# Expert tokens scattered in three parts by place, chunks and results moved by plain transfers, results fetched by place

## The diff under test

The kernel places the picks of groups 0 to 1, 2 to 4 and 5 to 6 as three separate lists, with 35, 49 and 35 chunks. When the places of one list are known, GpSimd scatters the normed rows from SBUF to those places of a DRAM array that was cleared beforehand, during the first edge pass. SyncE then loads whole chunks with plain transfers into eight buffers and stores each chunk's results plainly. GpSimd fetches each pick's result by its place, in the three parts, and VectorE adds the groups, five of them between the chunks. The token numbers with their one-hots are gone, the expert loop is unrolled (119 chunks), and ScalarE runs the exponentials of the group before ahead of a group's norms. The diff is cut to its core; most removed lines, which the code above shows, are left out.

```diff
-EXP_TURN = 4
-EXP_CHUNKS = -(-(PICKS + N_EXP - 1) // EXP_TURN) * EXP_TURN
+PART_GROUPS = (2, 3, 2)
+PARTS = len(PART_GROUPS)
+PART_FROM = [sum(PART_GROUPS[:j]) for j in range(PARTS + 1)]
+PART_BLOCKS = [TBLK * n for n in PART_GROUPS]
+PART_CAP = [TOP_K * n + N_EXP - 1 for n in PART_BLOCKS]
+CAP_AT = [sum(PART_CAP[:j]) for j in range(PARTS + 1)]
+EXP_CHUNKS = CAP_AT[PARTS]
+EXP_LOAD = 8
+XC_BUFS = 8
+YC_BUFS = 4
+CLEAR_CHUNKS = 7
+CLEARS = EXP_CHUNKS // CLEAR_CHUNKS
+CLEAR_GAP = 20
+COMBINE_FROM = (54, 61, 101, 109, 116)
...
+            sp.wait_ge(zeros_set, 1)
+            pieces = [(j, at) for j in range(PARTS) for at in range(0, PART_CAP[j], CLEAR_CHUNKS)]
+            for n, (j, at) in enumerate(pieces):
+                sp.wait_ge(added, LIST_ENTRIES + CLEAR_GAP * (n + 1))
+                sp.dma_start(blocked(xc_dram[j][at * P:(at + CLEAR_CHUNKS) * P, :]),
+                             zeros[:, :].unsqueeze(1).to_broadcast([P, CLEAR_CHUNKS, D])).then_inc(cleared, 16)
...
+
+            def part_of(m):
+                j = [j for j in range(PARTS) if m >= CAP_AT[j]][-1]
+                return j, slice((m - CAP_AT[j]) * P, (m - CAP_AT[j] + 1) * P)
+
+            def load_chunk(m):
+                if m in CAP_AT:
+                    j = CAP_AT.index(m)
+                    sp.wait_ge(sent[j], 16 * TOP_K * PART_BLOCKS[j])
+                if m >= XC_BUFS:
+                    sp.wait_ge(t1_done, m - XC_BUFS + 1)
+                j, chunk_rows = part_of(m)
+                sp.dma_start(xc[:, m % XC_BUFS, :], xc_dram[j][chunk_rows, :]).then_inc(xc_in[m % XC_BUFS], 16)
+
+            def store_chunk(m):
+                sp.wait_ge(y_ready, m + 1)
+                j, chunk_rows = part_of(m)
+                sp.dma_start(y_dram[j][chunk_rows, :], yc[:, m % YC_BUFS, :]).then_inc(y_stored[m % YC_BUFS], 16)
+
+            sp.wait_ge(h_free, TGRP - 1)
+            sp.wait_ge(x1_ready, TGRP)
             for e in range(N_EXP):
...
+                sp.dma_start(b2_sb[:, e, :], b2[e, :].partition_broadcast(P)).then_inc(bias_loaded, 16)
+            stored, out_groups = 0, 0
+            for m in range(EXP_CHUNKS):
+                load_chunk(m)
+                if m >= XC_BUFS + 3:
+                    store_chunk(stored)
+                    stored += 1
+                if out_groups < len(COMBINE_FROM) and m - XC_BUFS >= COMBINE_FROM[out_groups] + TBLK + 1:
+                    sp.wait_ge(grp_done, out_groups + 1)
+                    store(out_groups)
+                    out_groups += 1
...
+            def send(j):
+                first, blocks = TBLK * PART_FROM[j], PART_BLOCKS[j]
+                pool.wait_ge(places_ready, j + 1)
+                if j == 0:
+                    pool.wait_ge(cleared, 16 * CLEARS)
+                for r in range(TOP_K):
+                    for b in range(blocks):
+                        c = pick_column(first + b, r)
+                        pool.indirect_dma_start(xc_dram[j], bass.IndirectOffsetOnAxis(ap=places[:, c:c + 1], axis=0),
+                                                rows[:, first + b, D:2 * D], None).then_inc(sent[j], 16)
+
+            def fetch(j):
+                first, blocks = TBLK * PART_FROM[j], PART_BLOCKS[j]
+                for slot in range(YC_BUFS):
+                    pool.wait_ge(y_stored[slot], 16 * len(range(slot, CAP_AT[j + 1], YC_BUFS)))
+                for g in range(PART_FROM[j], PART_FROM[j + 1]):
+                    for t in range(g * TBLK, (g + 1) * TBLK):
+                        for r in range(TOP_K):
+                            c = pick_column(t, r)
+                            pool.indirect_dma_start(y_room(t, r), None, y_dram[j],
+                                                    bass.IndirectOffsetOnAxis(ap=places[:, c:c + 1], axis=0)).then_inc(y_in[g], 16)
+
+            for j in range(PARTS):
+                send(j)
+            pool.wait_ge(sent[0], 16 * TOP_K * PART_BLOCKS[0])
+            pool.wait_ge(sent[1], 16 * TOP_K * PART_BLOCKS[1])
+            fetch(0)
+            pool.wait_ge(sent[2], 16 * TOP_K * PART_BLOCKS[2])
+            pool.wait_ge(grp_done, PART_FROM[1])
+            fetch(1)
+            pool.wait_ge(grp_done, PART_FROM[1])
+            fetch(2)
...
                 stds(g)
-                norms(g)
                 if g:
                     exps(g - 1)
+                norms(g)
                 copy_xt(g)
...
+            def gelu_of(m, e):
+                par = m % 2
                 act.wait_ge(l1_done, m + 1)
-                if not early:
+                if m >= 2:
                     act.wait_ge(l2_done, m - 1)
                 for f in range(2):
                     act.activation(hidT[:, par, f * P:(f + 1) * P], bank[2 + par][:, f * P:(f + 1) * P], ACT.Gelu,
...
+                                   bias=b1_all[:, ds(e, 1), f]).then_inc(gelu_done, 1)
+
             act.wait_ge(twice_ready, 1)
...
+            act.wait_ge(ct_ready, PARTS)
+            for m in range(EXP_CHUNKS):
+                if m % EXP_LOAD == 0:
+                    e = chunk_experts(m)
+                gelu_of(m, e[m % EXP_LOAD])
+                if m % 2 == 0 and m // 2 < BLOCKS:
+                    base(m // 2)
...
+            def count_picks(j):
+                mask, _ = masks(j)
+                width = TOP_K * PART_BLOCKS[j]
+                step(v.tensor_tensor(mask, expert_f[:, place_columns(j)].unsqueeze(1).to_broadcast([P, N_EXP, width]),
+                                     iota8_f[:, :].unsqueeze(2).to_broadcast([P, N_EXP, width]), ALU.is_equal))
+                v.tensor_reduce(c8[:, 0, 0:N_EXP], mask, AX.X, ALU.add).then_inc(pcounts_ready, 1)
+
+            def place_picks(j):
+                mask, scan = masks(j)
+                columns = place_columns(j)
+                dve.wait_ge(ptotals_done, j + 1)
...
+                for e in range(N_EXP):
+                    last = v.tensor_tensor_scan(scan[:, e, :], mask[:, e, :], mask[:, e, :], c8[:, 3, e:e + 1],
+                                                ALU.add, ALU.max)
+                step(last)
+                step(v.tensor_tensor(scan, scan, mask, ALU.mult))
+                step(v.tensor_reduce(pick_pos[:, columns], scan.rearrange("p e c -> p c e"), AX.X, ALU.add))
+                step(v.tensor_scalar(places[:, columns], pick_pos[:, columns], -1.0, None, ALU.add))
+                v.sem_inc(places_ready, 1)
+
+            def chunk_table(j):
+                cap = PART_CAP[j]
+                at_chunk = cmp_chunk.rearrange("p (m e) -> p m e", e=N_EXP)
...
+            part_of_last = {PART_FROM[j + 1] - 1: j for j in range(PARTS)}
+            step(v.memset(exp_row[:, EXP_CHUNKS:EXP_CHUNKS + EXP_LOAD], 0))
             products_of(0)
             diffs(0)
             products_of(1)
             diffs(1)
+            counted = None
             for g in range(TGRP):
                 norm(g)
+                if counted is not None:
+                    place_picks(counted)
+                    chunk_table(counted)
+                    counted = None
                 if g + 2 < TGRP:
                     products_of(g + 2)
-                scale(g)
                 if g:
                     less_peak(g - 1)
+                scale(g)
                 if g + 2 < TGRP:
                     diffs(g + 2)
                 if g:
                     shares(g - 1)
+                    counted = part_of_last.get(g - 1)
+                    if counted is not None:
+                        count_picks(counted)
             dve.wait_ge(coef_ready, TGRP)
             v.tensor_scalar(twice[:, :], rstd[:, :], 1.0, None, ALU.add).then_inc(twice_ready, 1)
             less_peak(TGRP - 1)
             shares(TGRP - 1)
...
+            count_picks(PARTS - 1)
+            place_picks(PARTS - 1)
+            chunk_table(PARTS - 1)
+
+            def expert_turn(m, e):
+                par = m % 2
+                if m < EXP_CHUNKS:
+                    if m >= 2:
+                        dve.wait_ge(l1_done, m - 1)
+                    v.tensor_copy(w1_cur[:, par, :], w1_sb[:, ds(e[m], 1), :, :].rearrange("p a k f -> p (a k f)"))\
+                        .then_inc(w1_ready, 1)
+                    dve.wait_ge(t1_done, m + 1)
+                    v.tensor_copy(xcT[:, par, :], bank[par][:, 0:D]).then_inc(xcT_ready, 1)
+                n = m - 3
+                if n >= 0:
+                    slot = n % YC_BUFS
+                    dve.wait_ge(l2_done, n + 1)
+                    if n >= YC_BUFS:
+                        dve.wait_ge(y_stored[slot], 16 * (n // YC_BUFS))
+                    v.tensor_tensor(yc[:, slot, :], bank[6 + n % 2][:, 0:D],
+                                    b2_sb[:, ds(e[n], 1), :].rearrange("p a d -> p (a d)"), ALU.add).then_inc(y_ready, 1)
+
+            def combine(g, j):
+                t = g * TBLK + j
+                if j == 0:
+                    dve.wait_ge(y_in[g], 16 * TOP_K * TBLK)
```

(215 more changed lines are left out.)

192 lines of the change are left out of this document (16 added, 176 removed).

## What the kernel has to compute

```python
def reference(x, src, dst, ...):
    edge_index = jnp.stack([src, dst])                    # 106250 edges
    x = x + _L0_gnn_ref(_layernorm(x, axis=-1), edge_index, ...)   # tanh of an edge sum
    x = x + _L0_ffn_ref(_layernorm(x, axis=-1)[None], ...)[0]
    return x

def _moe(tokens, router_w, w1, b1, w2, b2):
    probs = softmax(tokens @ router_w.T)
    rw, re = top_k(probs, 2)
    rw = rw / max(rw.sum(-1), 1e-12)
    combine = zeros((N, E)).at[arange(N)[:, None], re].set(rw)
    out = tokens
    for e in range(8):
        h = gelu(tokens @ w1[e] + b1[e])                   # w1, w2: 8 x 256 x 256
        out = out + combine[:, e:e + 1] * (h @ w2[e] + b2[e])
    return out
```

## Baseline

| what | value |
|---|---|
| time, median of 3 runs (lowest, highest) | 2843.45 us (2841.16, 2846.1) |
| the profiled execution: its time, its span | 2851.16 us, 2849.2 us |
| mean granted TensorE clock | 0.879 |
| TensorE busy | 2119.9 us (74%) |
| VectorE busy | 2125.3 us (75%) |
| ScalarE busy | 746.6 us (26%) |
| GpSimd busy | 1845.5 us (65%) |
| HBM read, written | 271.58 MB, 39.84 MB |

### Its profile

One profiled execution on the slowest core, in us unless ns is written; L12 is line 12 of the kernel. 1 busy time (PEld: TensorE's weight loads), 2 busy tenths in 40 slices (PEclk: granted clock), 3 DMA queues, 4 the chain that ended last, 5 costly groups with the idle time before them and its releaser, 6 DMA issues.

```text
span 2849.2 us, 44067 instructions
## 1 busy us (share of the span) xinstructions
PE 2119.9 (74%) x6238; PEld 1039.1 (36%) x6239; DVE 2125.3 (75%) x5760; ACT 746.6 (26%) x2117; POOL 1845.5 (65%) x1908
## 2 busy tenths in 40 slices
PE   0767777677777777739999999999999955577870
PEld 0533433333444444312222222222222224266660
DVE  7678877776777777688888888888888877754446
ACT  9811111000000000023333333333333356133330
POOL 0167777777777777767777777777777720067770
PEclk9977667877988899869999999999999975589995
DMA  3133333353333333343333333333333362023338
GB/s 112 65 105 102 102 101 104 103 165 104 105 105 104 104 105 104 104 144 105 104 104 105 105 104 104 105 105 104 104 105 104 104 195 91 28 83 99 100 99 286
DMA packets 159746, 312.12 MB, mean 110 GB/s; under 512 B 36870, under 2 KB 99273, under 8 KB 159689
## 3 DMA queue, kind: packets, MB, share of 16 engines
q0 software_dynamic: 90240, 246.54, 29.5%
q1 hardware_dynamic: 69449, 65.01, 7.0%
HBM read 271.58 MB, written 39.84 MB: 109 GB/s over the span
## 4 chain that ended last, share of the span: by engine, by line
POOL 33%; DMA 23%; issue 18%; PE 8%; DVE 5%; ACT 4%; ACTq 3%; POOLq 1%; DVEq 1%; SPq 0%
POOL ring L464 32%; DMA ring<-h_rows,stage 10%; DMA ring<-xw_rows,stage 8%; PE ps L1391 4%; DMA ring<-x_rows,stage 4%; PE ps L1508 2%; ACTq L613 2%; ACT stage L607 1%; ACT rows L695 1%; DMA ring<-pick_rows 1%; PE ps L1497 1%; DVE rows L1305 1%; ACT ring L626 1%; PE ps L1517 1%; DVE big L1103 1%
## 5 line engine op out<-in xcount | busy, mean ns | idle before, releaser
L1391 PE MATMUL ps<-ring,onehot 128*128 x3712 | 1676.0, 565 | 420.9 <-ACTq L628 233.8
L949 DVE TENSOR_TENSOR rows<-rows,ps 128x257 f32 (+1 forms) x1856 | 1029.6, 555 | 464.6 <-PE ps L1391 442.1
L1391 PEld LDWEIGHTS ps<-ring,onehot 128*128 128x128 f32 x3712 | 670.0, 211 | 1414.9 <-issue 1385.0
L464 POOL DMA_INDIRECT ring<-xw_rows,stage x832 | 802.8, 965 | 264.0 <-issue 226.4
L464 POOL DMA_INDIRECT ring<-h_rows,stage x832 | 802.5, 965 | 258.5 <-issue 227.7
L936 DVE TENSOR_SCALAR onehot<-iota_row,erow,nblk 128x128 f32<-128x128 f32 x1888 | 692.7, 369 | 2.4 <-issue 2.0
L626 ACT ACTIVATE ring<-ring 128x256 f32<-128x256 f32 x832 | 346.4, 416 | 674.2 <-DMA ring<-h_rows,stage 674.2
L607 ACT COPY stage<-idx_i 128x8 int32 (+1 forms) x208 | 40.8, 197 | 925.8 <-DMA ring<-xw_rows,stage 629.8
L488 POOL DMA_INDIRECT ring<-x_rows,stage x108 | 108.9, 1009 | 232.0 <-ACT stage L726 206.4
L817 DVE TENSOR_TENSOR big<-big 128x256 f32<-128x256 f32 x448 | 170.1, 421 | 3.8
L506 POOL DMA_INDIRECT pick_rows<-ring,stage x108 | 107.7, 997 | 35.4 <-issue 27.1
(11 more groups left out here) (189 smaller groups left out, 1240.9 us busy)
## 6 DMA issues: line engine op xcount, KB each, us to landing
ring<-xw_rows,stage POOLq DMA_INDIRECT x832, 2.8
ring<-h_rows,stage POOLq DMA_INDIRECT x832, 2.7
ring<-pick_rows SPq DMA_DIRECT2D x14, 896.0 KB, 8.6
xw_rows<-rows SPq DMA_DIRECT2D x7, 896.0 KB, 4.1
h_rows<-rows SPq DMA_DIRECT2D x7, 896.0 KB, 4.2
x_rows<-rows SPq DMA_DIRECT2D x7, 896.0 KB, 4.0
rows<-in_x SPq DMA_DIRECT2D x6, 896.0 KB, 10.5
ring<-in_x SPq DMA_DIRECT2D x7, 768.0 KB, 6.8
```

The costliest lines, as they stand in the source:

```text
L464: pool.indirect_dma_start(ring[:, (slot + 1) % TURN, 0:D], None, table, bass.IndirectOffsetOnAxis(ap=stage[:, h, c:c + 1], axis=0))\
L949: v.tensor_tensor(row, row, bank[(GROUP * h + c) % ACC_BUFS][:, 0:width], ALU.add).then_inc(added, 1)
L1391: mm(bank[s % ACC_BUFS][:, 0:width], onehot[:, h, c, :], ring[:, ds(chunks[c] % TURN, 1), 0:width].rearrange("p a d -> p (a d)"), start=Tr ...
```

## On the chip

Faster: a run takes 3.3% less time than it did.

The changed kernel takes 2751.39 us (median of 4 runs, 2745.14 to 2753.97) where the kernel before, beside it, takes 2844.45 us (median of 4 runs): the ratio is 0.9669, with a 95% interval of 0.9654 to 0.9684. That is 93 us less. The profiled execution has a span of 2750.7 us, against 2849.2 us; the spans differ by more than the medians, as the execution of the kernel before that was profiled took 2851.16 us, 6.7 us over its median.

What follows compares the result with a forecast made beforehand. TensorE was taken to bound the expert loop: start near 2455 us, 262 us for 119 chunks plus 8 us low clock ends near 2725 us; 58 us more gives a 2783 us span, 6 us less 2778 us, between 2752 and 2812.

Steps and rivals of the forecast that it cites:

- The first chunk is multiplied near 2455 us: Start of the experts: chunks begin near 2455 us in place of about 2502 us, after the last choice at 2443.8 us.
- the 10 us estimated for placing the last part: Between the last expert choice and the first chunk: only the last part remains to be placed, estimated at 10 us.
- The new order, exponentials ahead of norms, about pays for placing the first two parts: In the groups: moving the exponentials ahead of the norms should about offset placing the first two parts.
- The first 70 scatters run while the later groups are normed: Before the experts: the first 70 scatters run on GpSimd, idle there, while later groups are still normed.
- GpSimd limits the old loop, TensorE the new one: Expert loop: two indirect transfers per chunk on GpSimd set 2.64 us a chunk; without them TensorE bounds it.
- A chunk takes 2.2 us, and the low clock costs 8 us: 270 us for 119 chunks: Expert loop: 2.2 us a chunk with waits and combining, 262 us for 119, plus 8 us low clock at the start.
- The 2.09 us that the prediction started from: Expert loop: TensorE's time per chunk at full clock, from 110.91 us busy for 741 matmuls, 14 a chunk.
- The sum: Whole kernel: chunks end near 2725 us, the span near 2783 us, and the time is 2778 us.
- 28 fetches, landing, adds and store take 58 us: After the chunks: 28 fetches at 1.3 us, a landing, seven blocks' adds and the last store, 58 us against 62.
- The time is 6 us shorter than the span, as in the run before: Whole kernel: measured time lies 6 us under the profiled span of 2783 us, as in an earlier run.
- Clearing the 15.6 MB of chunk rows in the first edge pass costs nothing: First gather pass, where GpSimd issues: clearing 15.6 MB was counted as nothing.
- The rival: Expert loop: 238 SyncE transfers each holding the queue 2.06 us, 4.1 us a chunk, about 3005 us; slower given 0.06.

## Review

### Why the prediction was right in direction and too slow by 27 us

The forecast was 2778 us, with a range of 2752 to 2812; 2751.39 us is just below it. The measured gain has two main causes, one of 40 us in the chunk loop and one of 52 us ahead of it.

In the chunk loop of the kernel before, GpSimd issued two indirect transfers for every chunk, and TensorE waited for them. With only the results' scatters taken out of that kernel, and each chunk's results stored plainly by SyncE, it took 2779.93 us in place of 2846.05, and TensorE was busy for 193.00 of 193 us. In the changed kernel the chunk stage fell from 280.1 to 240.5 us.

Ahead of the chunks, the kernel before placed all picks at once, and VectorE was the engine that worked: for 53.15 of 58 us, most of it on 98 pairs of one-hots, while GpSimd was busy for 0.75 us. This is the window of that stretch, and these are the groups of the one-hots:

```profile
2444.00:2502.00 58.00, 28.02 (x104) 11.24 (x104) 53.15 (x244) 0.28 (x2) 0.75 (x1) 0.50 0.00 0
```

```profile
L1230 DVE TENSOR_SCALAR ring<-iota_h,big,idx_i 128x128 bf16<-128x128 f16 x98 | 30.5, 311 | 0.0
...
L1229 DVE TENSOR_SCALAR ring<-iota_h,big 128x108 bf16<-128x108 f16 x98 | 24.1, 246 | 1.2 <-PE ps L1486 1.0
```

Scatters by place have taken over the work of the one-hots, and those of the first part run while later groups are normed. The 61.5 us between the last choice and the first chunk became 9.4. With every scatter put behind the last placing, they were 46.3 us, and the changed kernel took 2795.26 us in place of 2751.39. So about 37 of the 52 us come from scattering beside the groups, and the other 15 from what replaced the one-hots; no run took the one-hots alone out of the kernel before.

- **The first chunk is multiplied near 2455 us.** It was, at 2456.9 us, and the 10 us estimated for placing the last part were 9.4. But the moment came out by luck, as the next step failed and two things that are not the change made up for it. With four chunk buffers in place of eight, and nothing altered ahead, the first transpose came at 2462.2 us.
- **The new order, exponentials ahead of norms, about pays for placing the first two parts.** It did not: from their first product to the last choice the groups take 6.7 us more. In the kernel before, the order alone shortened the way from the first to the last norms by 6 us. In the changed kernel the two cycles that hold a placing take 23.8 us (2356.15 to 2379.90) and 22.6 us, where the others take 15.3, so the placings add 16 us. The difference would be 9.5 us but for the last group's 28 matmuls ahead of the choice. They took 3.32 us in this profile, at a granted clock of 0.78, between the two levels, and 6.16 us at 0.50 (1.2 GHz) in the kernel before and again in the changed kernel with four chunk buffers. TensorE had worked for about 3 of the 10 us ahead of them in both profiles of the changed kernel, and no run shows why the clock rose in one of them. Besides, the groups began 3.0 us earlier. Neither is the change: in the kernel before with its results stored plainly, and nothing altered ahead, the last choice also came 6.3 us earlier, by an earlier start (3.6 us) and the same quicker matmuls (3.45 us). Here they are in the kernel before and in the changed one:

```profile
2434.18 6.16 PE ps L1468 x28
```

```profile
2440.67 3.32 PE ps L1455 x28
```

- **The first 70 scatters run while the later groups are normed.** Only 42 of them had been issued at the last choice. The other 28, and the 28 of the last part, ran beside the first chunks until 2520.7 us, and TensorE did not wait for them.
- **GpSimd limits the old loop, TensorE the new one.** Both held: one indirect transfer fewer per chunk let TensorE run without a gap, and the changed kernel's TensorE is busy for 199.70 of 200 us.
- **A chunk takes 2.2 us, and the low clock costs 8 us: 270 us for 119 chunks.** This is the step that failed. The stage took 240.5 us. The pace is 1.98 us a chunk, and 119 times 1.98 is 236 us, so that the slow start and the drain together cost 5 us. The 2.09 us that the prediction started from were read off a window in which TensorE kept waiting: 110.91 us for 741 matmuls is 150 ns each, where the window without waits has 199.70 us for 1411, 142 ns each. So a busy time read between waits was 6% too long per matmul. Part of that are the transposes, ahead of which TensorE waited: 286 ns on average there, against 273 in the stretch without waits; no run shows where the rest comes from. The prediction then added waits, which no longer occur. Each of the two makes some 13 us of the error, and the low clock some 3. The adding of finished blocks between the chunks costs nothing, since TensorE does not wait for it. The chain of the kernel before held the better number: chunks that had no gather to wait for lay 1.98 us apart.

```profile
2513.27 0.89 PE ps L1508 x8
...
2515.25 0.89 PE ps L1508 x8
```

- **The sum.** With the chunk stage as it was measured, 241 us in place of 270, the sum ends at 2749 us. That this is so near 2751.39 is partly chance, as the next two steps missed by 5 and 7 us in opposite directions.
- **28 fetches, landing, adds and store take 58 us.** They took 53.3 us. The first fetch was issued at 2700.19 us and the last at 2734.37 us, 1.27 us for each; with the last one's 0.95 us the issuing took 35 us, against 36, and the rest is shorter by 4 us.
- **The time is 6 us shorter than the span, as in the run before.** It was not: the median is 2751.39 us and the span of the profiled execution 2750.7 us. How far an execution that was profiled lies from the median did not carry over from one kernel to the other.
- **Clearing the 15.6 MB of chunk rows in the first edge pass costs nothing.** It held: the first gather of the second edge pass was issued at 1248.5 us, against 1249.3 us before, although the 17 stores of 896 KB ran in the first pass.
- **The rival: SyncE, which now issues all chunk loads and result stores, could be held for 2.06 us by each, and the gain be lost.** It was not: the median transfer of 128 KB held it for 0.32 us, shown by these lines of its timeline in the changed kernel:

```profile
2466.51 0.32 SPq L443 DMA_DIRECT2D expert_results<-ring  x1
2467.70 0.41 SPq L438 DMA_DIRECT2D ring<-expert_rows  x1
2468.49 0.32 SPq L443 DMA_DIRECT2D expert_results<-ring  x1
```

The stores that held it for 2 us in the kernel before stood behind loads of 896 KB, in a stretch that moved 350 to 373 GB/s. The Trainium skill, on its page "DMA: Bandwidth & Descriptors", section "Issuing engine by pattern", gives simple loads and stores to the sync engine and indirect ones to GpSimd, and calls the sync path generally faster. The traces agree: a plain transfer held its engine for 0.32 us, an indirect one of the same 128 KB held GpSimd for about 0.95 us and 0.30 us passed before the next.

### What to carry to other kernels

An engine that issues an indirect transfer in and another out of every step of a loop can be its limit while no single engine looks saturated; one of the two transfers moved elsewhere was enough here. Do the irregular half once, in a stretch in which the issuing engine is idle, and let the loop move whole chunks plainly from another queue. When the limit is to pass to TensorE, take its pace from a stretch where it runs without waits, as the old loop had among its first chunks, and add no waits to a busy time that was read between waits.

### What the hardware showed that was not expected

Scatters that ran beside the groups took up to 2.81 us where the median is 0.97. The seven long ones, of 1.62 us or more, all began while VectorE ran an operation of 2 us on two tensors of SBUF. In the changed kernel, the timeline of GpSimd and that of VectorE:

```profile
2385.50 2.81 POOL L529 DMA_INDIRECT expert_rows<-rows,idx_i  x1 [0.30 <-issue]
2388.61 0.97 POOL L529 DMA_INDIRECT expert_rows<-rows,idx_i  x1 [0.30 <-issue]
2389.89 0.97 POOL L529 DMA_INDIRECT expert_rows<-rows,idx_i  x1 [0.30 <-issue]
2391.16 2.42 POOL L529 DMA_INDIRECT expert_rows<-rows,idx_i  x1 [0.30 <-issue]
...
2402.19 1.98 POOL L529 DMA_INDIRECT expert_rows<-rows,idx_i  x1 [0.30 <-issue]
```

```profile
2385.44 2.03 DVE L1104 TENSOR_TENSOR rows<-rows,ring 128x1792 f32<-128x1792 f32 x1
...
2390.73 2.02 DVE L1091 TENSOR_TENSOR rows<-rows,hi_room 128x1792 f32<-128x1792 f32 x1
...
2401.30 2.03 DVE L1104 TENSOR_TENSOR rows<-rows,ring 128x1792 f32<-128x1792 f32 x1
```

Each of the three long scatters ends 0.83 to 0.84 us after the VectorE operation that it met: 2388.31 after 2387.47, 2393.58 after 2392.75, 2404.17 after 2403.33 us. The scatter at 2389.89 us, under way when the next operation began, kept its 0.97 us. With every scatter put behind the groups, none took more than 1.22 us. The Trainium skill, page "SBUF — State Buffer", section "SBUF: two separate sides", says that GpSimd and VectorE hold a shared pair of ports as an exclusive lock, and that a VectorE operation with two inputs in SBUF takes it against a GpSimd operation that reads SBUF. The trace agrees, if the issue of a scatter, which takes its places from SBUF, counts as such an operation: the scatters wait for the end of the VectorE operation and are not slowed in proportion. It cost no time here, since GpSimd then sat idle for 11.65 us until the places of the second part were known.
